# Gelu stage: a ring of eight slices, the second product four slices behind, and VectorE's work on three batches in another order

## The chip, the cores and the metric

The kernel runs on one core of a Trainium2 chip. The core has five engines that run side by side and wait for each other through semaphores: TensorE (PE in the rows; its weight loads are PEld), VectorE (DVE), ScalarE (ACT), GpSimd (POOL) and SyncE (SP), which issues most transfers. The metric is the device time of one execution in microseconds (us). Before the change it is 1944.75 us, the median of 3 runs (1941.92 to 1945.41).

## The reference

The block attends from x to a context and then to itself, runs a Gelu feed-forward layer, adds that to x through a gate, and then routes every token to two of eight experts. The stage that changes is the middle one, from `x1` to the routing (4096 tokens in 8 batches of 512, D = 256, F = 1024):

```python
inter = jax.nn.gelu(x1 @ fi_w + fi_b, approximate=False)      # 256 -> 1024
h = inter @ fo_w + fo_b + x1                                  # 1024 -> 256
h = (h - mean(h)) * rsqrt(var(h) + LN_EPS) * fo_g + fo_be     # layer norm
y = x + tanh(g_xattn) * h
hn = layernorm(y)                                             # and an RMS norm
logits = einsum('bsh,eh->bse', rms_weight * hn_rms, gate_w)
top_w, top_i = top_k(softmax(logits), 2)                      # two experts per token
# the experts' outputs, weighed, are added to y's half of the output
```

Products run as three matmuls on a high and a low part of each float (high*high, high*low, low*high), so each operand is split: ScalarE makes the high part, VectorE or GpSimd subtracts it to make the low part.

## The kernel before

Three phases follow each other: attention, the Gelu stage (`gelu_phase`) and the experts. In the Gelu stage every engine runs `period(i, gelu, first, second, following)` for i = 0 to 9, each period with eight slots s = 0 to 7. Period i does the Gelu work of batch i (`gelu`, i < 8), the norms and the gate of batch i-1 (`first`), the routing of batch i-2 (`second`) and the transposes of batch i+1 (`following`). The order within each engine is written out by hand in these `period` functions; nothing schedules it. "Period 5" below is i = 5. Periods 8 and 9 have no Gelu work and drain what is left.

In slot s of a Gelu period:

- TensorE runs the **first product** of slice s (L1541: 6 matmuls of 512 columns into one of two PSUM banks; it waits until the Gelu of slice s-2 has read that bank). Then it runs the **second product** of slice s-3 (`second_product`, L1507: 12 matmuls of 256 columns that add up over the eight slices in four PSUM banks, `ps_g` banks 2 to 5). In slots 0 to 2 that is still the batch before. Besides, `turn_hn` (slot 1) transposes the hidden rows of batch i-2, the logits product with `gate_hi/gate_lo` (slot 3, 24 matmuls of 8 columns) gives the expert logits, `turn_in` (slots 4 and 6) transposes the next batch, and slot 5 ranks the picks.
- ScalarE applies Gelu to slice s (L1262) and copies it to the high part (L1270). `high_hn`, `output` and `high_in` fill slots 1, 2, 4 and 6.
- The low part of a slice is made by GpSimd for slices 3 and 4 (L1208, `POOL_LO`) and by VectorE for the others (`low_slice`, L1297).
- VectorE further does `low_hn`, `layer_sum` (L1306: four instructions that read the second product out of PSUM), `layer_moments` (L1312 to L1325), `route_to_picks` (L1374 to L1399, a chain of some 20 small instructions from the logits to the two picks of each token), `gated_sum` (L1334), `sum_moments`, `route_to_slots` (L1415 to L1429), `hidden` (L1351) and `low_in`.
- GpSimd further does `residual` (L1144) and `base` (L1149), one instruction each on 128 x 1024 floats, two small powers (`s_root_of`, `y_root_of`), and in slot 7 `scatter` (L1172): eight indirect DMAs that write the rows of batch i-2 to the experts' lists, once `route_to_slots` has their places.

Where these meet: the first second product of a batch (mt = 0) starts the four PSUM banks anew, so it waits for the four `layer_sum` instructions of the batch before (L1516). The first product of the next period waits for both `low_in` (L1535). The high and low slices lie in rings of 4, and ScalarE waits for the second product of the slice four before (L1267, L1269).

Of the kernel before, what the change touches and what calls it, by code (L numbers as in the profile page):

```python
# [4 lines left out]
F32 = mybir.dt.float32  # L5
# [8 lines left out]
P = 128  # L14
# [52 lines left out]
ROUTE_STEPS = 24  # L67
UPS, LAG = 3, 4
# [928 lines left out]
def gelu_phase(nc, ctx, A, scratch):  # L997
# [32 lines left out]
    in_hi = sb("gelu_hi", [P, 4, S], F32R)  # L1030
    in_lo = sb("gelu_lo", [P, 4, S], F32R)
# [21 lines left out]
    BANK = {"hn0": 6, "hn1": 7, "lg": 6, "rank": 6}  # L1053

# [42 lines left out]
    with nc.Block() as block:  # L1097
# [39 lines left out]
        def _(pool):  # L1137
# [60 lines left out]
            def period(i, gelu, first, second, following):  # L1198
                for s in range(KF):
                    if gelu and s == 1:  # L1200
                        residual(i)
                    if first and s == 2:
                        base(i - 1)
                    if first and s == 3:
                        s_root_of(i - 1)
                    if gelu and s in POOL_LO:
                        pool.wait_ge(in_hi_made, i * KF + s + 1)
                        pool.tensor_tensor(in_lo[:, s % 4], gelu_out[:, s % 4],  # L1208
                                           in_hi[:, s % 4].bitcast(F32), ALU.subtract) \
                            .then_inc(lo_pool, 1)  # L1210
                    if first and s == 6:
                        y_root_of(i - 1)
                    if second and s == 7:
                        scatter(i - 2)
# [6 lines left out]
        def _(act):  # L1221
# [29 lines left out]
            def period(i, gelu, first, second, following):  # L1251
                for s in range(KF):
                    if gelu:
                        act.wait_ge(fi_mm, i * KF + s + 1)
                        n, m = i * KF + s - 4, (s - 4) % KF
                        if n >= 0:
                            done = n // KF
                            if m in POOL_LO:
                                act.wait_ge(lo_pool, done * len(POOL_LO) + POOL_LO.index(m) + 1)
                            else:  # L1260
                                act.wait_ge(lo_dve, done * len(DVE_LO) + DVE_LO.index(m) + 1)
                        act.activation(gelu_out[:, s % 4], ps[:, FI + s % 2], ACT.Gelu, bias=fi_col(s)) \  # L1262
                            .then_inc(gelu_made, 1)
                        act.wait_ge(gelu_made, i * KF + s + 1)
                        if n >= 0:
                            if m == KF - 1:
                                act.wait_ge(fo_done, QT * (n // KF + 1))  # L1267
                            else:
                                act.wait_ge(fo_mm, (KF - 1) * (n // KF) + m + 1)  # L1269
                        act.activation(in_hi[:, s % 4], gelu_out[:, s % 4], ACT.Copy) \  # L1270
                            .then_inc(in_hi_made, 1)
# [5 lines left out]
                    if s in (4, 6) and following:  # L1277
                        high_in(i + 1, (s - 4) // 2)
# [4 lines left out]
        def _(dve):  # L1283
# [11 lines left out]
            def low_slice(i, s):  # L1295
                dve.wait_ge(in_hi_made, i * KF + s + 1)
                dve.tensor_tensor(in_lo[:, s % 4], gelu_out[:, s % 4],  # L1297
                                  in_hi[:, s % 4].bitcast(F32), ALU.subtract).then_inc(lo_dve, 1)

            def layer_sum(b):  # L1300
# [3 lines left out]
                for qt in range(QT):  # L1304
                    dve.wait_ge(fo_done, b * QT + qt + 1)
                    dve.tensor_tensor(s_tok[:, qt], ps[:, FO + qt, 0:D], x2_tok[:, b % 3, qt],  # L1306
# [140 lines left out]
            def period(i, gelu, first, second, following):  # L1447
                for s in range(KF):
                    if s == 2:
                        if second:  # L1450
                            for mt in range(KD):
                                low_hn(i - 2, mt)
                        if first:
                            layer_sum(i - 1)
                    if s == 3 and first:
                        layer_moments(i - 1)
                    if s == 4:
                        if second:
                            begun[0] = route_to_picks(i - 2)
                        if first:  # L1460
                            gated_sum(i - 1)
                        if following:
                            low_in(i + 1, 0)
                    if s == 5 and first:
                        sum_moments(i - 1)
                    if s == 6:
                        if second:
                            route_to_slots(i - 2, begun[0])
                        if following:
                            low_in(i + 1, 1)  # L1470
                        if first:
                            hidden(i - 1)
                    if gelu and s in DVE_LO:
                        low_slice(i, s)
# [4 lines left out]
        def _(pe):  # L1479
# [27 lines left out]
            def second_product(b, mt):  # L1507
# [6 lines left out]
                for qt in range(QT):  # L1514
# [3 lines left out]
                    terms = split_products(in_hi[:, mt % 4, c], in_lo[:, mt % 4, c], fo_hi[:, mt],  # L1518
                                           fo_lo[:, mt])
                    for n, (left, right) in enumerate(terms):  # L1520
                        ins = pe.matmul(ps[:, FO + qt, 0:D], left, right, start=mt == 0 and n == 0,
# [9 lines left out]
            def period(i, gelu, first, second, following):  # L1531
                for s in range(KF):
# [11 lines left out]
                    if s < 3 and first:  # L1544
                        second_product(i - 1, KF - 3 + s)
                    if s >= 3 and gelu:
                        second_product(i, s - 3)
# [3 lines left out]
                    if s == 3 and second:  # L1551
# [10 lines left out]
                    if s == 4 and following:  # L1562
# [10 lines left out]
                    if s == 6 and following:  # L1573
# [480 lines left out]
```

## Time and profile before

| | us |
|---|---|
| Median of 3 runs (lowest, highest) | 1944.75 (1941.92, 1945.41) |
| The profiled execution's own time | 1946.28 |
| Its span, from the first to the last instruction | 1944.3 |
| TensorE busy in the span | 1776.3 (91%) |
| VectorE busy in the span | 1392.8 (72%) |
| Periods 2 to 7 of the Gelu stage begin at | 1072.28, 1100.21, 1129.68, 1159.34, 1188.99, 1219.35 |
| Drain (periods 8 and 9), until the experts' phase begins | 1248.42 to 1303.3 |

Times in the rows are us from the span's start. A timeline row gives the start, the length, the engine, the line of the kernel, the operation, what it writes and reads, how many alike follow each other (x4), and in brackets how long the engine sat idle before it and what released it. Matmuls overlap, so the pace of TensorE is read from one start to the next, not from the length of a row.

### The profile page before, as it was taken

To read this page: it belongs to the slowest core of one execution; us is meant where nothing else is said; L and a number is where in the kernel's file an instruction comes from. 1 tells how busy PE (TensorE), PEld (TensorE's weight loads), DVE (VectorE), ACT (ScalarE), POOL (GpSimd) and SP (SyncE) were. 2 spreads that over 40 slices of the span, in tenths; PEclk is the share of its full clock that TensorE was granted. 3 is DMA by queue.
4 is the path that set the end of the run, shared out by engine and by line. 5 is a ranking of instruction groups with operands and counts; after the bars stand their busy time and mean duration, and the time that the engine had idled before them with its cause. 6 is when DMAs were issued, how large, how long until landed. Compare 5 with 4: busy or idle time off the path is not lost. (4 is left out here: it accounts for less than half of the span.)

```text
span 1944.3 us, 36358 instructions
## 1 busy us (share of the span) xinstructions
PE 1776.3 (91%) x12326; PEld 1318.7 (68%) x12326; DVE 1392.8 (72%) x2783; ACT 1226.6 (63%) x2315; POOL 1191.6 (61%) x1107
## 2 busy tenths in 40 slices
PE   3999999999999999999959999815999999999995
PEld 2555555555555555555428988715999999999995
DVE  4888887887888888888815877744666667667662
ACT  2377676776777777767735545405777777777773
POOL 5457554674656655544355566633787777788785
PEclk8799999998999999999988999857999999999998
DMA  6655665546656455565212222226766676667762
GB/s 175 141 114 96 141 141 117 131 104 109 140 126 140 107 125 105 130 137 111 49 68 74 82 74 85 77 84 232 227 213 217 214 227 217 224 205 226 227 215 31
DMA packets 125622, 275.07 MB, mean 141 GB/s; under 512 B 15843, under 2 KB 57955, under 8 KB 125053
## 3 DMA queue, kind: packets, MB, share of 16 engines
q1 hardware_dynamic: 109692, 251.14, 47.0%
q0 software_dynamic: 14304, 18.72, 4.8%
q10 hardware_dynamic: 1440, 2.89, 0.5%
q8 instruction: 98, 1.61, 0.4%
q14 instruction: 88, 0.71, 0.1%
HBM read 196.50 MB, written 75.92 MB: 140 GB/s over the span
## 5 line engine op out<-in xcount | busy, mean ns | idle before, releaser
L714 DVE TENSOR_REDUCE nz<-ps 128x1 f32<-128x512 f32 x1024 | 651.0, 684 | 166.9 <-PE ps L901 164.8
L627 ACT ACTIVATE spare<-ps 128x512 f32<-128x512 f32 x1024 | 571.3, 601 | 266.1 <-PE ps L911 262.0
L1825 POOL TENSOR_TENSOR u_lo<-u_f,u_hi 128x256 fp32r<-128x256 f32 x273 | 377.7, 1394 | 145.8 <-ACT u_hi L1859 144.5
L1931 PE MATMUL ps_e<-x_hi,we_hi 128*128 128x256 f32 x1092 | 312.7, 286 | 4.9 <-DVE we_lo L1745 4.9
L1931 PE MATMUL ps_e<-x_lo,we_hi 128*128 128x256 f32 x1092 | 305.5, 280 | 0.0
L1931 PE MATMUL ps_e<-x_hi,we_lo 128*128 128x256 f32 x1092 | 305.5, 280 | 0.0
L911 PEld LDWEIGHTS ps<-qst,kst 52*128 52x128 f32 x1024 | 101.7, 184 | 278.3 <-ACT spare L627 189.4
L901 PE MATMUL ps<-kst,qst 50*128 50x512 f32 x1024 | 262.5, 441 | 18.1 <-DMA qst<-parts_kept 11.2
L923 PE MATMUL ps<-spare,vaug 128*32 128x512 f32 x2048 | 274.5, 608 | 0.0
L911 PE MATMUL ps<-qst,kst 52*128 52x512 f32 x1024 | 269.0, 502 | 4.8 <-ACT spare L627 3.7
L1785 DVE TENSOR_TENSOR u_f<-ps_e,silu 128x256 f32<-128x256 f32 x273 | 115.1, 422 | 181.4 <-ACT silu L1890 179.4
L1745 DVE TENSOR_TENSOR we_lo<-we_raw,we_hi 128x1792 fp32r<-128x1792 f32 x117 | 236.3, 2021 | 0.7 <-ACT we_hi L1848 0.7
L901 PEld LDWEIGHTS ps<-kst,qst 50*128 50x128 f32 x1024 | 194.9, 309 | 37.4 <-issue 19.3
L1931 PEld LDWEIGHTS ps_e<-x_hi,we_hi 128*128 128x128 f32 x1092 | 207.2, 190 | 5.6 <-issue 5.0
L1931 PEld LDWEIGHTS ps_e<-x_lo,we_hi 128*128 128x128 f32 x1092 | 206.4, 189 | 0.0
L1931 PEld LDWEIGHTS ps_e<-x_hi,we_lo 128*128 128x128 f32 x1092 | 206.2, 189 | 0.0
L1848 ACT ACTIVATE we_hi<-we_raw 128x1792 fp32r<-128x1792 f32 x117 | 198.5, 1699 | 1.1 <-DMA we_raw<-in_experts_w 1.1
L1890 ACT ACTIVATE silu<-ps_e 128x256 f32<-128x256 f32 x273 | 103.1, 378 | 108.0 <-PE ps_e L1931 107.9
L1947 PE MATMUL ps_e<-we_hi,u_hi 128*128 128x256 f32 x546 | 152.4, 279 | 1.3 <-POOL u_lo L1825 1.3
L1947 PE MATMUL ps_e<-we_hi,u_lo 128*128 128x256 f32 x546 | 151.9, 278 | 0.0
L1947 PE MATMUL ps_e<-we_lo,u_hi 128*128 128x256 f32 x546 | 151.5, 277 | 0.0
L1859 ACT ACTIVATE u_hi<-u_f 128x256 fp32r<-128x256 f32 x273 | 112.6, 413 | 44.7 <-DVE u_f L1785 44.7
(225 smaller groups left out, 3568.5 us busy)
## 6 DMA issues: line engine op xcount, KB each, us to landing
we_raw<-in_experts_w SPq DMA_DIRECT2D x117, 896.0 KB, 4.7
parts_kept<-parts SPq DMA_DIRECT2D x64, 512.0 KB, 4.4
kst<-parts_kept SPq DMA_DIRECT2D x192, 128.0 KB, 4.3
qst<-parts_kept SPq DMA_DIRECT2D x192, 128.0 KB, 5.0
x_raw<-xs SPq DMA_DIRECT2D x39, 259.0 KB, 2.8
maxima<-nsplit SPq DMA_DIRECT2D x64, 128.0 KB, 3.3
x<-sum_tok SPq DMA_DIRECT2D x16, 512.0 KB, 2.7
x_tok<-x SPq DMA_DIRECT2D x16, 512.0 KB, 4.0
```

Of the source, the lines that this page charges most:

```text
L627: act.activation(probs[:, e % 8], ps[:, score_bank(e, par)], ACT.Exp, scale=SCALE).then_inc(exp_made, 1)
L714: dve.tensor_reduce(nz[:, g % 2, place:place + 1], ps[:, max_bank(m, par)], AX.X, ALU.max, negate=True).then_inc(max_made, 1)
L901: pe.matmul(ps[:, max_bank(m, par)], queries[:, qt], kst[block, par, pair, :], start=True, stop=True).then_inc(max_mm, 1)
L911: pe.matmul(ps[:, score_bank(e, par)], kst[block, par, pair, kt * P:(kt + 1) * P], qst[block, par, pair, :], start=True, stop=True).then_i ...
L923: ins = pe.matmul(ps[32 * j:32 * j + 32, OUT], vaug[:, par, kt, G * g + j], probs[:, (4 * kt + j) % 8], start=kt == 0, stop=kt == QT - 1, ...
L1745: dve.tensor_tensor(w_lo[:, k, c], w_raw[:, c], w_hi[:, k, c].bitcast(F32), ALU.subtract).then_inc(wlo_made, 1)
L1785: dve.tensor_tensor(u_f[:, q % UPS], ps[:, q % UPS, GR:2 * GR], silu[:, q % UPS], ALU.mult).then_inc(u_made, 1)
L1825: pool.tensor_tensor(u_lo[:, it], u_f[:, q % UPS], u_hi[:, it].bitcast(F32), ALU.subtract).then_inc(ulo_made, 1)
L1848: act.activation(w_hi[:, k, c], w_raw[:, c], ACT.Copy).then_inc(whi_made, 1)
L1859: act.activation(u_hi[:, it], u_f[:, (n * KI + it) % UPS], ACT.Copy) \
L1931: ins = pe.matmul(ps[:, q % UPS, c * GR:(c + 1) * GR], left, right, start=m == 0, stop=m == len(terms) - 1)
L1947: ins = pe.matmul(ps[:, OUT_BANK + GT * k + t, 0:D], left, right, start=it == 0 and m == 0, stop=it == KI - 1 and m == len(terms) - 1)
```

## The change

The rings of the high and low slices get eight places instead of four. The second product runs four slices behind the first instead of three, so that slots 0 to 3 still finish the batch before. ScalarE now waits, before it writes a high slice, for the second product of the same slice of the batch before. VectorE makes its low slice first in each slot. Its order over the slots becomes: `low_hn` in 1, `route_to_picks` in 2, `layer_sum`, `layer_moments` and the first `low_in` in 3, the second `low_in`, `gated_sum` and `sum_moments` in 5, `route_to_slots` in 6 and `hidden` in 7. On TensorE the logits product moves from slot 3 to 2 and the transposes of the next batch from 4 and 6 to 3 and 5; ScalarE's copies of them follow. On GpSimd the two powers move behind the low slices. `fo_bank` only names the bank that was named before.

```diff
+FO_LAG = 4
...
-    in_hi = sb("gelu_hi", [P, 4, S], F32R)
-    in_lo = sb("gelu_lo", [P, 4, S], F32R)
+    in_hi = sb("gelu_hi", [P, KF, S], F32R)
+    in_lo = sb("gelu_lo", [P, KF, S], F32R)
...
+    def fo_bank(qt):
+        return ps[:, FO + qt, 0:D]
...  GpSimd, period
-                    if first and s == 3:
-                        s_root_of(i - 1)
                     if gelu and s in POOL_LO:
                         pool.wait_ge(in_hi_made, i * KF + s + 1)
-                        pool.tensor_tensor(in_lo[:, s % 4], gelu_out[:, s % 4],
-                                           in_hi[:, s % 4].bitcast(F32), ALU.subtract) \
+                        pool.tensor_tensor(in_lo[:, s], gelu_out[:, s % 4],
+                                           in_hi[:, s].bitcast(F32), ALU.subtract) \
                             .then_inc(lo_pool, 1)
-                    if first and s == 6:
+                    if first and s == 5:
+                        s_root_of(i - 1)
+                    if first and s == 7:
                         y_root_of(i - 1)
...  ScalarE, period
-                        if n >= 0:
-                            if m == KF - 1:
-                                act.wait_ge(fo_done, QT * (n // KF + 1))
+                        if i:
+                            if s == KF - 1:
+                                act.wait_ge(fo_done, QT * i)
                             else:
-                                act.wait_ge(fo_mm, (KF - 1) * (n // KF) + m + 1)
-                        act.activation(in_hi[:, s % 4], gelu_out[:, s % 4], ACT.Copy) \
+                                act.wait_ge(fo_mm, (KF - 1) * (i - 1) + s + 1)
+                        act.activation(in_hi[:, s], gelu_out[:, s % 4], ACT.Copy) \
                             .then_inc(in_hi_made, 1)
...
-                    if s in (4, 6) and following:
-                        high_in(i + 1, (s - 4) // 2)
+                    if s in (3, 5) and following:
+                        high_in(i + 1, (s - 3) // 2)
...  VectorE, period
-                    if s == 2:
-                        if second:
-                            for mt in range(KD):
-                                low_hn(i - 2, mt)
+                    if gelu and s in DVE_LO:
+                        low_slice(i, s)
+                    if s == 1 and second:
+                        for mt in range(KD):
+                            low_hn(i - 2, mt)
+                    if s == 2 and second:
+                        begun[0] = route_to_picks(i - 2)
+                    if s == 3:
                         if first:
                             layer_sum(i - 1)
-                    if s == 3 and first:
-                        layer_moments(i - 1)
-                    if s == 4:
-                        if second:
-                            begun[0] = route_to_picks(i - 2)
-                        if first:
-                            gated_sum(i - 1)
+                            layer_moments(i - 1)
                         if following:
                             low_in(i + 1, 0)
-                    if s == 5 and first:
-                        sum_moments(i - 1)
-                    if s == 6:
-                        if second:
-                            route_to_slots(i - 2, begun[0])
+                    if s == 5:
                         if following:
                             low_in(i + 1, 1)
                         if first:
-                            hidden(i - 1)
-                    if gelu and s in DVE_LO:
-                        low_slice(i, s)
+                            gated_sum(i - 1)
+                            sum_moments(i - 1)
+                    if s == 6 and second:
+                        route_to_slots(i - 2, begun[0])
+                    if s == 7 and first:
+                        hidden(i - 1)
...  TensorE, period
-                    if s < 3 and first:
-                        second_product(i - 1, KF - 3 + s)
-                    if s >= 3 and gelu:
-                        second_product(i, s - 3)
+                    if s < FO_LAG and first:
+                        second_product(i - 1, KF - FO_LAG + s)
+                    if s >= FO_LAG and gelu:
+                        second_product(i, s - FO_LAG)
...
-                    if s == 3 and second:
+                    if s == 2 and second:
                         b = i - 2
...
-                    if s == 4 and following:
+                    if s == 3 and following:
                         turn_in(i + 1, 0)
...
-                    if s == 6 and following:
+                    if s == 5 and following:
                         turn_in(i + 1, 1)
```

On VectorE, at the routing of a batch in a middle period, this stands before (L1388 to L1399 end the picks; L1334 is `gated_sum`, and the L1312 behind it `sum_moments`):

```order
L1384 MAX_INDEX idx<-max,logits 128x8 x4
L1388 TENSOR_TENSOR hn_tok<-max 128x4
L1390 CAST chosen_f<-idx 128x8
L1391 CAST hn_tok<-idx 128x4
L1392 COPY running<-running 128x8
L1395 TENSOR_TENSOR onehot<-experts,chosen_f 128x32 x2
L1399 TENSOR_TENSOR picks<-onehot 128x32
L1334 SCALAR_TENSOR_TENSOR gx_tok<-s_tok,s_rstd,gx_tok 128x256 x4
L1312 BN_STATS g_stats<-gx_tok 128x6 x4
```

and after the change (L1392 to L1403 end the picks; L1310 is `layer_sum`; L1316 to L1325 belong to `layer_moments`):

```order
L1388 MAX_INDEX idx<-max,logits 128x8 x4
L1392 TENSOR_TENSOR hn_tok<-max 128x4
L1394 CAST chosen_f<-idx 128x8
L1395 CAST hn_tok<-idx 128x4
L1396 COPY running<-running 128x8
L1399 TENSOR_TENSOR onehot<-experts,chosen_f 128x32 x2
L1403 TENSOR_TENSOR picks<-onehot 128x32
L1310 TENSOR_TENSOR s_tok<-ps_g,x_tok 128x256 x4
L1316 BN_STATS g_stats<-s_tok 128x6 x4
L1318 COPY g_settled<-g_stats 128x1
L1320 BN_AGGR g_mv<-g_stats 128x2 x4
```

The picks of batch i-2 used to stand behind the sums and moments of batch i-1; now they stand in front of the sums.

On GpSimd, from one scatter to the next in a middle period, this stands before (L1208 are the low slices 3 and 4, L1154 and L1159 the powers):

```order
L1172 DMA xs<-hn_tok,slot_now 35072x259 x8
L1144 TENSOR_TENSOR x_tok<-x_tok,row_fo_b 128x1024
L1149 TENSOR_TENSOR gx_tok<-gx_tok,row_fo_be 128x1024
L1154 TENSOR_TENSOR s_rstd<-s_var,neg_half 128x4
L1208 TENSOR_TENSOR gelu_lo<-gelu_out,gelu_hi 128x512 x2
L1159 TENSOR_TENSOR y_rstd<-y_var,neg_half 128x8
L1167 IOTA hn_tok 128x4
L1172 DMA xs<-hn_tok,slot_now 35072x259 x8
```

and after (L1210 are the low slices, L1158 and L1163 the powers):

```order
L1176 DMA xs<-hn_tok,slot_now 35072x259 x8
L1148 TENSOR_TENSOR x_tok<-x_tok,row_fo_b 128x1024
L1153 TENSOR_TENSOR gx_tok<-gx_tok,row_fo_be 128x1024
L1210 TENSOR_TENSOR gelu_lo<-gelu_out,gelu_hi 128x512 x2
L1158 TENSOR_TENSOR s_rstd<-s_var,neg_half 128x4
L1163 TENSOR_TENSOR y_rstd<-y_var,neg_half 128x8
L1171 IOTA hn_tok 128x4
L1176 DMA xs<-hn_tok,slot_now 35072x259 x8
```

`residual`, `base` and the two low slices now follow each other without the power between them; the scatter still stands in front of them.

## Rows read from the trace of the kernel before

**Rows 1.** Windows of two periods, a slow stretch and the drain.

```profile
core 0: us, PE busy (x) PEld busy (x) DVE busy (x) ACT busy (x) POOL busy (x), PEclk, DMA share, GB/s
1100.21:1129.68 29.47, 27.55 (x188) 25.02 (x186) 23.19 (x80) 15.01 (x25) 18.45 (x15) 1.00 0.26 90
...
1159.34:1188.99 29.65, 27.71 (x187) 25.03 (x187) 23.00 (x83) 14.99 (x24) 18.48 (x15) 1.00 0.24 90
...
1206.00:1209.40 3.40, 3.40 (x14) 3.02 (x13) 3.26 (x25) 1.32 (x2) 2.70 (x3) 0.50 0.50 158
1248.42:1303.30 54.88, 16.03 (x106) 14.95 (x104) 24.48 (x115) 6.67 (x13) 28.70 (x29) 0.58 0.22 78
```

**Rows 2.** Waits, 1040 to 1250 us: total us, times, longest us.

```profile
PE ps_g L1521 <- DVE s_tok L1306: 5.0, 4, 1.4
...
PE ps_g L1490 <- DVE g_lo L1286: 2.3, 3, 1.1
```

**Rows 3.** Timeline, TensorE, period 5 (columns as told above).

```profile
1159.34 0.50 PE L1490 MATMUL ps_g<-g_hi,fi_hi 128*128 128x512 f32 x1 [0.59 <-DVE g_lo L1286]
...
1168.83 0.40 PE L1490 MATMUL ps_g<-g_hi,fi_hi 128*128 128x512 f32 x1
...
1171.68 0.36 PE L1521 MATMUL ps_g<-fo_hi,gelu_hi 128*128 128x256 f32 x1 [1.29 <-DVE s_tok L1306]
...
1173.18 0.17 PE L1490 MATMUL ps_g<-gate_hi,hn_hi 128*128 128x8 f32 x1
...
1175.77 0.48 PE L1490 MATMUL ps_g<-g_hi,fi_hi 128*128 128x512 f32 x1
...
1177.24 0.28 PE L1521 MATMUL ps_g<-fo_hi,gelu_hi 128*128 128x256 f32 x1
...
1179.04 0.48 PE L1490 MATMUL ps_g<-g_hi,fi_hi 128*128 128x512 f32 x1
```

**Rows 4.** Timeline, GpSimd, period 5 and the start of 6.

```profile
1159.49 1.04 POOL L1172 DMA_INDIRECT xs<-hn_tok,slot_now  x1 [1.24 <-DVE slot_now L1429]
...
1169.41 2.37 POOL L1144 TENSOR_TENSOR x_tok<-x_tok,row_fo_b 128x1024 f32<-128x1024 f32 x1
1171.74 2.38 POOL L1149 TENSOR_TENSOR gx_tok<-gx_tok,row_fo_be 128x1024 f32<-128x1024 f32 x1
...
1177.95 2.70 POOL L1208 TENSOR_TENSOR gelu_lo<-gelu_out,gelu_hi 128x512 fp32r<-128x512 f32 x2
...
1189.13 1.04 POOL L1172 DMA_INDIRECT xs<-hn_tok,slot_now  x1 [1.25 <-DVE slot_now L1429]
```

**Rows 5.** Timeline, VectorE, period 5.

```profile
1171.10 1.42 DVE L1306 TENSOR_TENSOR s_tok<-ps_g,x_tok 128x256 f32<-128x256 f32 x4 [1.52 <-remote]
1172.44 2.23 DVE L1297 TENSOR_TENSOR gelu_lo<-gelu_out,gelu_hi 128x512 fp32r<-128x512 f32 x1
...
1178.16 0.18 DVE L1375 COPY logits<-ps_g 128x32 f32<-128x32 f32 x1
...
1179.59 1.08 DVE L1388 TENSOR_TENSOR hn_tok<-max 128x4 f32<-128x4 f32 x1
...
1181.37 1.67 DVE L1334 SCALAR_TENSOR_TENSOR gx_tok<-s_tok,s_rstd,gx_tok 128x256 f32<-128x256 f32 x4
...
1185.61 0.68 DVE L1297 TENSOR_TENSOR gelu_lo<-gelu_out,gelu_hi 128x512 fp32r<-128x512 f32 x1
```

**Rows 6.** Timeline, VectorE, in periods 1 and 6.

```profile
1070.89 5.18 DVE L1351 TENSOR_SCALAR hn_tok<-gx_tok,g_mv,y_rstd 128x256 f32<-128x256 f32 x4
...
1209.40 1.26 DVE L1391 CAST hn_tok<-idx 128x4 f32<-128x4 uint32 x1
```

**Rows 7.** Timeline, GpSimd, in the same two places.

```profile
1072.80 2.47 POOL L1149 TENSOR_TENSOR gx_tok<-gx_tok,row_fo_be 128x1024 f32<-128x1024 f32 x1
...
1209.34 1.29 POOL L1208 TENSOR_TENSOR gelu_lo<-gelu_out,gelu_hi 128x512 fp32r<-128x512 f32 x1 [0.30 <-ACT gelu_hi L1270]
```

**Rows 8.** Timeline, ScalarE, period 5.

```profile
1170.95 0.69 ACT L1262 ACTIVATE gelu_out<-ps_g,fi_b 128x512 f32<-128x512 f32 x1 [2.15 <-PE ps_g L1490]
```

More of the change, by code:

```diff
@@ L1296, in low_slice @@
                 dve.wait_ge(in_hi_made, i * KF + s + 1)
-                dve.tensor_tensor(in_lo[:, s % 4], gelu_out[:, s % 4],
-                                  in_hi[:, s % 4].bitcast(F32), ALU.subtract).then_inc(lo_dve, 1)
+                dve.tensor_tensor(in_lo[:, s], gelu_out[:, s % 4],
+                                  in_hi[:, s].bitcast(F32), ALU.subtract).then_inc(lo_dve, 1)
             def layer_sum(b):
@@ L1305, in layer_sum @@
                     dve.wait_ge(fo_done, b * QT + qt + 1)
-                    dve.tensor_tensor(s_tok[:, qt], ps[:, FO + qt, 0:D], x2_tok[:, b % 3, qt],
+                    dve.tensor_tensor(s_tok[:, qt], fo_bank(qt), x2_tok[:, b % 3, qt],
                                       ALU.add).then_inc(sum_made, 1)
@@ L1517, in second_product @@
                     c = slice(qt * P, (qt + 1) * P)
-                    terms = split_products(in_hi[:, mt % 4, c], in_lo[:, mt % 4, c], fo_hi[:, mt],
+                    terms = split_products(in_hi[:, mt, c], in_lo[:, mt, c], fo_hi[:, mt],
                                            fo_lo[:, mt])
                     for n, (left, right) in enumerate(terms):
-                        ins = pe.matmul(ps[:, FO + qt, 0:D], left, right, start=mt == 0 and n == 0,
+                        ins = pe.matmul(fo_bank(qt), left, right,
+                                        start=mt == 0 and n == 0,
                                         stop=mt == KF - 1 and n == len(terms) - 1)
```

## Prediction

> **What bounds the kernel now.** I looked first at the busy time by period. A Gelu period of 29.65 us has TensorE busy for 27.71 us at full clock, VectorE for 23.00 [rows 1]: TensorE sets the pace, and only its idle time can be won. The waits name that idle time: 5.0 us in four waits for the sums of the batch before, 2.3 us in three for the second low part of the next batch [rows 2]. The timeline of period 5 shows both. The last slot before the wait starts its first product at 1168.83; a first product takes 1.47 us (1175.77 to 1177.24), so the second product was due at 1170.30 and came at 1171.68: 1.38 us for the sums; at 1159.34 the period begins 0.59 us late [rows 3]. Without the two, a period would be 29.65 - 1.38 - 0.59 = 27.7 us. The other engines' timelines then tell whether what the change puts in the way fits into 27.7 us.
>
> **What the change removes.** The second product has one more slot, so the sums get a slot in which TensorE does other work, and the second `low_in` comes a slot earlier, beside the Gelu of slots 5 to 7. Both waits go in periods in which VectorE is on time: 2.0 us each. The ring of eight removes a wait of ScalarE that costs TensorE nothing. The number of matmuls, of GpSimd instructions and of VectorE instructions stays; so do the DMAs, and SyncE's loads keep their order. Before the routing and the scatters overlap (periods 2 and 3), I take -2.0 us in all.
>
> **What it puts in the way.** In a middle period the sums of batch i-1 now stand behind the picks of batch i-2, and these wait for the logits product. Count from a period's first matmul, without waits: logits product at 9.49 (1159.34 to 1168.83, its new place, at the end of slot 2), done 2.59 later (1173.18 to 1175.77), at 12.1; then a first product 1.47, a second product with the transposes 1.80 (1177.24 to 1179.04) and a first product 1.47; the sums are needed at 16.8, and 10.9 remain to the period's end [rows 3]. Picks take 3.2 us before (1178.16 to the next instruction at 1181.37), of which 0.9 was a wait (L1388 ran 1.08 us for four columns) [rows 5]. So 2.3 us would do: sums from 14.5 on, in time. The whole question is that 0.9 us wait, and how it grows.
>
> **Why it grows.** L1388 ended at 1180.67, as the two low slices of GpSimd did (1177.95 + 2.70 = 1180.65) [rows 4, 5]. The low slice at 1172.44 took 2.23 instead of 0.68 us, to just past the end of `base` at 1174.12 [rows 4, 5]. In period 1 four instructions of `hidden` lasted 5.18 us, past the end of `base` at 1075.27, and in period 6 a cast of four columns lasted 1.26, to the end of the low slice that had begun 0.06 us before it [rows 6, 7]. So a VectorE instruction of these kinds stands still until a large GpSimd instruction has ended, and when the next GpSimd instruction follows at once, the next VectorE instruction stands still again.
>
> The Trainium skill ("SBUF — State Buffer", Who interferes with whom) gives the same as a rule: VectorE and GpSimd share a port pair as an exclusive lock, and a VectorE instruction with two SBUF inputs contends with a GpSimd instruction that reads SBUF. The trace agrees at L1388 (1.08 us). By that rule alone four of the picks' instructions would be caught (L1388, both L1395, L1399).
>
> Now the places. GpSimd's row after a scatter that begins at S is: `residual` at S + 9.9 (1159.49 to 1169.41), `base` at S + 12.25, to S + 14.6, two low slices to S + 17.3 [rows 4]; the change takes the power between them away, so they run without a gap. VectorE's chain from the start of the sums (E) to the next scatter: sums 1.34 (1171.10 to 1172.44), moments 3.5 (end of the low slice, 1174.67, to 1178.16), then 1181.37 to 1189.13, 7.76, with a `low_in` and a low slice in it, and two more of these, 0.68 each [rows 4, 5]: S' = E + 14.0. TensorE goes on with the first sum at E + 0.36, begins the next period 10.9 later, at E + 11.3, which is S' - 2.7, and ends its logits product 12.1 later, at S' + 9.4. L1388 comes 1.43 later (1178.16 to 1179.59) [rows 5], at S' + 10.8: inside `residual`. The loop holds itself there, since both ends hang on E. The instructions behind L1388 then meet `base` and the low slices. From the last of these ends, 0.7 us remain to the sums (1180.67 to 1181.37) [rows 5]. With one GpSimd instruction waited out, E' is S' + 13.0 and the period TensorE's own 27.7; with two, E' = S' + 15.3 and the period 14.0 + 15.3 = 29.3; with three, 14.0 + 16.65 = 30.65; with four, 14.0 + 18.0 = 32.0. Against 29.65 that is -2.0, -0.35, +1.0 and +2.35 in each of periods 4 to 7. The trace of before never shows the picks against four such instructions in a row; the bounds are none and four. I take three: the two waits of VectorE nearest to this, in `hidden` and at the cast, lost one instruction to each GpSimd instruction [rows 6, 7], and the picks have four or five that can be caught, of which some will fall into gaps.
>
> **The half clock.** With three, TensorE idles E' + 0.36 - (S' - 2.7 + 16.8) = 2.9 us in each of these periods, with four 4.3. A stretch of 3.4 us at a granted clock of 0.50 (the level of 1.2 GHz) stands in period 6 [rows 1], behind such a wait and the small logits matmuls; it costs 1.7 us. I take one or two more of them: +2.
>
> **The drain.** The picks of batch 6 now go before the sums of batch 7, and the logits product before the last second product. VectorE's chain thus starts behind 2.6 us of logits product rather than beside it, less one second product (1.5) that stood before it: +1.1, in a stretch of 54.88 us of which TensorE is busy for 16.03, so that nothing hides it [rows 1]. The bounds are 0, if VectorE's chain had been late for another reason, and 3.5, if the picks also wait out one `base` (2.38) there [rows 4]. I take +2.
>
> **Sum.** 4 x 1.0 - 2 + 2 + 2 = +6 on the profiled execution's own 1946.3 us (span 1944.3 and 2.0 around it): 1952.3. That execution stands 1.5 above the median of the runs, so 1951.
>
> **Rivals.** *The picks slip through* (faster): if tiny instructions mostly escape, or if the scatter starts 1 us later than I count or the logits come 1 us sooner, at most `residual` is waited out, and the periods fall to 27.7. For it speaks that L1388 alone was held among the picks of period 5 [rows 5], and that the margin at S' + 10.8 is below 1 us to the front of `residual`; against it, that behind this margin four GpSimd instructions stand in a row, 7.4 us long. 4 x -2.0 - 2, the half-clock stretch of period 6 gone (-1.7), drain 0 to +1: about -11, 1934.
>
> *Four are waited out* (slower still): as in `hidden`, each GpSimd instruction from `residual` to the second low slice takes one of the picks' instructions. A late report ends at the same place: the Gelu of the third slice began at 1170.95, 2.1 us after TensorE had gone on to the slot behind it at 1168.83 [rows 3, 8], and the sums came after 1.52 us of waiting at 1171.10 [rows 5], both some 11.5 us after the scatter began at 1159.49. If the logits' report, at S' + 9.4, is held as long, the picks meet `base` and both low slices and end no sooner. 4 x 2.35 - 2 + 5 of half clock + 3: +15, 1960. (The Trainium skill's rule on two inputs, told above, would give this case too.)
>
> *Two are waited out*: the sums' wait only changes its cause. 4 x -0.35 - 2 + 2: -1.4, 1943.
>
> **How the numbers follow.** Three: 0.29 (its own range 1947 to 1956); four: 0.23; two: 0.17; at most one: 0.31. A change of 0.2%, 3.9 us, is about what can be told from none. Slower by more holds the case of four and most of that of three, and a little of two with a bad drain: 0.51. Faster by more is the case of at most one: 0.30. Within: 0.19. The range reaches from the full gain, 1933, to four with a second half-clock stretch in each of two periods, 1963.
>
> **What would show it.** Right: L1392 (the L1388 of before), L1395, L1399 and L1403 last over 1 us in periods 4 to 7, each to the end of a GpSimd instruction; TensorE waits in slot 4 for `s_tok` 2 us and more; the periods' starts lie 30 to 31 us apart; the waits for `g_lo` are gone; more half-clock stretches. Wrong: picks of 2.3 to 3.2 us, periods under 28.5 us, no wait in slot 4.

## The result: slower, 1964.9 us, and the profile after

The changed kernel took 1964.93 us (median of 11 runs, 1958.29 to 1972.57) against 1945.41 for the kernel before in 11 runs beside it: a ratio of 1.0083, 95% interval 1.0066 to 1.0101. Ratios and intervals here come from all runs of both kernels; they are not the quotients of the medians (1.0100 here). Run again on another occasion it took 1961.18, ratio 1.0089 (1.0068 to 1.0111). The prediction was 1951 (1933 to 1963): the direction is right, the size is less than half of what came. The first median lies 2 us above the range, the second within it.

The profiled execution took 1967.35 (span 1965.4), 21.07 more than that of before. The Gelu stage, from the first matmul of batch 0 to the experts' first instruction, lasted 289.93 (1034.34 to 1324.27) instead of 275.82 (1027.49 to 1303.31): +14.1. It also began 6.85 later; that is not the change, since in the second profile of the same kernel it began at 1026.87 and lasted 290.8.

The windows of periods 2 to 6 and of the drain (columns as in [rows 1]):

```profile
1077.79:1106.69 28.90, 27.47 (x189) 25.10 (x187) 24.06 (x73) 15.02 (x25) 10.68 (x7) 1.00 0.17 56
1106.69:1141.91 35.22, 29.96 (x188) 27.19 (x187) 27.69 (x83) 15.00 (x25) 18.85 (x16) 0.90 0.23 76
1141.91:1173.26 31.35, 29.07 (x188) 26.40 (x187) 25.68 (x83) 15.01 (x25) 18.32 (x16) 0.95 0.25 85
1173.26:1204.61 31.35, 29.03 (x188) 26.27 (x187) 25.69 (x83) 14.99 (x25) 18.32 (x16) 0.95 0.26 85
1204.61:1235.94 31.33, 29.07 (x188) 26.21 (x187) 25.58 (x83) 15.00 (x25) 18.32 (x16) 0.95 0.20 69
...
1268.90:1324.27 55.37, 18.65 (x118) 17.39 (x116) 24.63 (x122) 6.68 (x13) 29.61 (x31) 0.61 0.21 77
```

Period 3 lost most, 35.22 against 29.47 [rows 1]; periods 4 to 6 took 31.3. TensorE's wait for the sums tripled, the answer to the 5.0 us in four of [rows 2] (waits, 1040 to 1270 us: total, times, longest); the five are 5.3 us in period 3, 1.7 to 1.8 in each of periods 4 to 6 and 4.9 in period 7. Its wait for `g_lo` at a period's start is gone:

```profile
PE ps_g L1522 <- DVE s_tok L1310: 15.4, 5, 5.3
```

VectorE in period 4. L1392 is the subtraction of four columns that was L1388 before [rows 5], L1310 the sums, L1433 the last step before a scatter:

```profile
1155.48 5.29 DVE L1392 TENSOR_TENSOR hn_tok<-max 128x4 f32<-128x4 f32 x1
1160.69 0.16 DVE L1394 CAST chosen_f<-idx 128x8 f32<-128x8 uint32 x1
...
1161.46 1.42 DVE L1310 TENSOR_TENSOR s_tok<-ps_g,x_tok 128x256 f32<-128x256 f32 x4
...
1175.24 0.17 DVE L1433 CAST slot_now<-slot_f 128x8 uint32<-128x8 f32 x1
```

GpSimd at the same time, the answer to [rows 4]:

```profile
1144.86 1.04 POOL L1176 DMA_INDIRECT xs<-hn_tok,slot_now  x1 [1.25 <-DVE slot_now L1433]
...
1154.79 2.39 POOL L1148 TENSOR_TENSOR x_tok<-x_tok,row_fo_b 128x1024 f32<-128x1024 f32 x1
1157.13 2.38 POOL L1153 TENSOR_TENSOR gx_tok<-gx_tok,row_fo_be 128x1024 f32<-128x1024 f32 x1
1159.46 1.27 POOL L1210 TENSOR_TENSOR gelu_lo<-gelu_out,gelu_hi 128x512 fp32r<-128x512 f32 x1
1161.75 1.28 POOL L1210 TENSOR_TENSOR gelu_lo<-gelu_out,gelu_hi 128x512 fp32r<-128x512 f32 x1 [1.02 <-ACT gelu_hi L1274]
```

One VectorE instruction stood still from 1155.48 to 1160.77, through `residual`, `base` and the first low slice (which ended at 1160.73), and went on in GpSimd's wait of 1.02 us. What came behind it took its usual time. Then the sums, and with them TensorE in slot 4:

```profile
1158.66 0.47 PE L1491 MATMUL ps_g<-g_hi,fi_hi 128*128 128x512 f32 x1
...
1162.03 0.36 PE L1522 MATMUL ps_g<-fo_hi,gelu_hi 128*128 128x256 f32 x1 [1.74 <-DVE s_tok L1310]
```

The second product was due 1.47 after 1158.66 and came 1.90 late. In period 3 the second low slice followed without a gap, and L1392 waited out four; first VectorE, then GpSimd:

```profile
1120.24 7.28 DVE L1392 TENSOR_TENSOR hn_tok<-max 128x4 f32<-128x4 f32 x1
```

```profile
1120.35 2.39 POOL L1148 TENSOR_TENSOR x_tok<-x_tok,row_fo_b 128x1024 f32<-128x1024 f32 x1
1122.70 2.35 POOL L1153 TENSOR_TENSOR gx_tok<-gx_tok,row_fo_be 128x1024 f32<-128x1024 f32 x1
1125.02 2.47 POOL L1210 TENSOR_TENSOR gelu_lo<-gelu_out,gelu_hi 128x512 fp32r<-128x512 f32 x2
```

In period 7 it was four again:

```profile
1249.51 6.49 DVE L1392 TENSOR_TENSOR hn_tok<-max 128x4 f32<-128x4 f32 x1
```

### The profile page after: what moved, and what is told of

Its sections match the earlier page's. It is cut to its first block and busy times, and to the rows that moved or that the text cites. A ratio compares the mean times of both kernels' runs of the same rounds, so it can differ in the third digit from the quotient of the medians.

```text
span 1965.4 us, 36354 instructions
## 1 busy us (share of the span) xinstructions
PE 1788.4 (91%) x12326; PEld 1324.8 (67%) x12326; DVE 1404.2 (71%) x2783; ACT 1227.4 (62%) x2315; POOL 1187.7 (60%) x1107
```

## The experiments

The theory is that GpSimd's row (`residual`, `base`, low slices, now without a gap) holds VectorE's picks, these hold the sums, and the sums TensorE. The rivals: the ring, the lag and TensorE's order cost the time by themselves, or the scatter does. "Stage" is the length of the Gelu stage in the run's profile (before 275.8, changed 289.9).

| | median us | ratio to before (95%) | stage |
|---|---|---|---|
| e1 additions on one column | 1930.97 | 0.995 (0.992, 0.9981) | 262.4 |
| e2 picks behind the sums | 1956.47 | 1.005 (1.0021, 1.0079) | 289.3 |
| e3 gaps in GpSimd's row | 1953.29 | 1.0049 (1.0025, 1.0072) | 285.1 |
| e4 subtraction behind the picks | 1968.18 (one run) | | 293.1 |
| e5 additions inside the scatter | 1947.21 | 0.9989 (0.9965, 1.0014) | 272.3 |
| e6 before, additions inside the scatter | 1935.79 | 0.9945 (0.9922, 0.9969) | 266.9 |
| e7 power back in the row | 1953.69 | 1.0041 (1.0016, 1.0066) | 282.2 |
| e8 before, ring and lag alone | 1944.65 | 0.9986 (0.9963, 1.001) | 274.8 |
| e9 before, powers late alone | 1956.75 | 1.0072 (1.0045, 1.01) | 283.5 |
| e10 before, ring, lag, additions inside the scatter | 1934.54 | 0.9946 (0.9923, 0.997) | 268.8 |

**e1: the row taken away.**

```diff
-                pool.tensor_tensor(x2_tok[:, b % 3], x2_tok[:, b % 3], row("fo_b"), ALU.add) \
+                pool.tensor_tensor(x2_tok[:, b % 3, :, 0:1], x2_tok[:, b % 3, :, 0:1], row("fo_b")[:, :, 0:1], ALU.add) \
```

and `base` alike. The run leaves out the additions on the other 255 of 256 columns.

> Leaves out the addition of fo_b and fo_be on 255 of 256 columns, so residual and base are a few tenths of a us instead of 2.39 and 2.38. In the changed kernel's trace L1392, a subtraction of 4 columns, lasts 5.29 to 7.28 us in periods 3 to 7, to the end of GpSimd's row residual, base, low slice (and the second low slice in periods 3 and 7). Theory A (the row holds VectorE's picks, and these hold the sums and TensorE): L1392 waits out at most the two low slices, under 2.7 us, the sums start 4.5 us earlier after a scatter begins, periods 4 to 6 fall from 31.35 to 27.7 to 28.6, TensorE's wait in slot 4 is under 1 us; the time falls from 1964.9 by 4 to 5 us in period 3 and by about 3 in each of periods 4 to 7: 1943 to 1950, or less with the half clock gone. Rival B (the ring of eight, the lag of four or TensorE's order cost the time, the stall only fills a wait): periods stay at 31, 1960 to 1968. Rival C (the scatter itself, its DMAs or a late report hold VectorE): L1392 still lasts 5 us, 1960 to 1968.

L1392 took 0.17 in all batches, TensorE never waited for the sums, and a middle period was TensorE's work and nothing else:

```profile
1144.81 0.17 DVE L1392 TENSOR_TENSOR hn_tok<-max 128x4 f32<-128x4 f32 x1
```

```profile
1158.49:1185.74 27.25, 27.25 (x188) 25.08 (x187) 21.66 (x83) 15.02 (x25) 14.16 (x16) 1.00 0.27 98
```

The ring, the lag, the order and the scatter were all there; only the two additions were gone. The stage is 27.5 shorter than the changed kernel's. Rivals B and C fall; the gain is larger than expected. That the run also moves less data (rival B' of e5) is answered by e6, which keeps both additions whole and has periods of 27.2.

**e2: the picks back behind the sums**, on VectorE alone.

```diff
-                    if s == 2 and second:
-                        begun[0] = route_to_picks(i - 2)
...
+                    if s == 4 and second:
+                        begun[0] = route_to_picks(i - 2)
```

> VectorE's picks go back behind the sums and moments (slot 4), all else stays as changed: ring of eight, second product four behind, TensorE's order, GpSimd's order. Theory A: the sums no longer stand behind a held instruction, so TensorE's wait in slot 4 (15.4 us in five waits) falls under 3 us in all; what is held by GpSimd's row is then an instruction of the moments, behind the sums, and costs TensorE only through the scatter; periods 28 to 30, 1935 to 1948. Rival B (the ring, the lag and TensorE's order cost the time): 1958 to 1968 with VectorE's old order too.

The waits for the sums did go, all of them, but another took their place:

```profile
PE ps_g L1571 <- DVE picks L1403: 12.1, 6, 2.6
```

The ranks (slot 5) now wait for picks that come late: with the second product four slices behind, VectorE itself stood idle for 26.7 us in seven waits for its end before it could take the sums. So 1956 lies between the theories, and tells only that the picks have no good place behind the sums in this order.

**e3: gaps.** GpSimd waits for its own result behind each of the four.

```diff
+                        pool.wait_ge(res_made, i + 1)
...
+                        pool.wait_ge(base_made, i)
...
+                        pool.wait_ge(lo_pool, i * len(POOL_LO) + POOL_LO.index(s) + 1)
```

> GpSimd waits for its own result behind residual, base and each low slice, so its row has short gaps; nothing else changes. Theory A1 (a held VectorE instruction gets its turn only when GpSimd's row has a gap): L1392 ends with residual, about 2 us after it began instead of 5.3, and what comes behind it either slips through the gaps or is held one instruction for each GpSimd instruction as the prediction counted; the sums start 0 to 4 us earlier after a scatter begins, periods 27.7 to 31, 1940 to 1965. Theory A2 (the turn goes by the end of a GpSimd instruction by itself, and L1392 has to wait for something else that ends with the row): L1392 still lasts 5 us, 1960 to 1970.

VectorE and GpSimd in period 4 (L1395 is the changed kernel's L1392, L1402 its L1399, L1406 its L1403):

```profile
1146.80 1.73 DVE L1395 TENSOR_TENSOR hn_tok<-max 128x4 f32<-128x4 f32 x1
1148.45 0.16 DVE L1397 CAST chosen_f<-idx 128x8 f32<-128x8 uint32 x1
...
1148.78 2.36 DVE L1402 TENSOR_TENSOR onehot<-experts,chosen_f 128x32 f32<-128x32 f32 x2
1151.18 1.21 DVE L1406 TENSOR_TENSOR picks<-onehot 128x32 bf16<-128x32 f32 x1
```

```profile
1146.10 2.39 POOL L1148 TENSOR_TENSOR x_tok<-x_tok,row_fo_b 128x1024 f32<-128x1024 f32 x1
1148.57 2.43 POOL L1153 TENSOR_TENSOR gx_tok<-gx_tok,row_fo_be 128x1024 f32<-128x1024 f32 x1
1151.07 1.27 POOL L1212 TENSOR_TENSOR gelu_lo<-gelu_out,gelu_hi 128x512 fp32r<-128x512 f32 x1
```

A gap of 0.08 us (1148.49 to 1148.57) ended L1395's stand, so A1 holds in this row. But the next instruction was then held by `base`, and the one behind it by the low slice: three instructions for three. This is the picture that the prediction had drawn for a row without gaps; there it is one instruction for the whole row, with about the same end.

**e4: which operations are held.** L1392 moved behind L1403, the end of the picks.

```diff
-                link(dve.tensor_tensor(hn_tok[:, k, :, GAP], max8[:, :, 0], max8[:, :, 1],
-                                       ALU.subtract))
...
                 dve.tensor_tensor(picks[:, :, :], onehot[:, 0], onehot[:, 1], ALU.add) \
                     .then_inc(picks_made, 1)
+                link(dve.tensor_tensor(hn_tok[:, k, :, GAP], max8[:, :, 0], max8[:, :, 1],
+                                       ALU.subtract))
```

> L1392 (two operands in SBUF, 4 columns) moves behind the last instruction of the picks; the first instruction that meets GpSimd's row is now a cast of 8 columns with one operand. Theory A with two operands: the two casts and the copy last 0.16 us each and pass, the first onehot (two operands) lasts about 4.5 us. Theory A with any small operation from SBUF to SBUF: the first cast lasts 5 us. In both the sums come as late as before and the time stays at 1958 to 1972. Rival D (L1392 waits for the scatter's DMAs, which read hn_tok, the tensor that L1392 writes): the casts to chosen_f and the onehots pass at once, the second cast, which also writes hn_tok, lasts 4 to 5 us.

```profile
1155.18 5.03 DVE L1392 CAST chosen_f<-idx 128x8 f32<-128x8 uint32 x1
1160.13 0.16 DVE L1393 CAST hn_tok<-idx 128x4 f32<-128x4 uint32 x1
```

```profile
1158.90 1.27 POOL L1210 TENSOR_TENSOR gelu_lo<-gelu_out,gelu_hi 128x512 fp32r<-128x512 f32 x1
```

A cast with one operand is held as long, to the end of the first low slice (1160.17), and it does not write `hn_tok`: two operands in SBUF are no condition, and the scatter's reads of `hn_tok` (rival D) are not the cause.

**e5: the same additions elsewhere.** `residual` of the next batch goes behind the second, `base` of the running one behind the fifth of a scatter's eight DMAs (in periods without a scatter both go into slot 7).

```diff
+                    if n in between:
+                        between[n]()
                     pool.indirect_dma_start(
...
+                        if following:
+                            between[2] = lambda: residual(i + 1)
+                        if gelu:
+                            between[5] = lambda: base(i)
```

> The changed kernel with residual and base moved ahead: residual of the next batch behind the second, base of the running batch behind the fifth of the eight DMAs of a scatter, both whole. GpSimd then has no row residual, base, low slice behind the scatter. In the run with one-column additions VectorE sits idle there (four waits of 0.5 to 1.9 us between a scatter's start and the logits), and TensorE went at 27.25 us a period. Theory A (the row and its place are the whole loss): residual holds at most one low slice that TensorE needs four slots later, base ends before the logits come, L1392 lasts 0.2 us, TensorE does not wait in slot 4, periods 3 to 7 take 27.2 to 28.0; 1929 to 1938. Rival A' (the additions only find other victims: low slices and hn_lo come late, the logits with them): periods 28.5 to 29.5, 1940 to 1947. Rival B' (one-column additions were fast for another reason, such as less SBUF traffic): above 1950.

TensorE's wait for the sums is gone and the stage is 17.7 shorter than the changed kernel's, but 9.8 longer than e1's, and 1947 is at the edge of A'. The additions found other victims: `residual`, 1171.68 to 1174.10, held the low slice ahead of `hn_lo`, and TensorE waited for `hn_lo` (1.1 us), hidden rows (2.5) and `g_lo` (2.1).

```profile
1172.21 2.45 DVE L1309 TENSOR_TENSOR gelu_lo<-gelu_out,gelu_hi 128x512 fp32r<-128x512 f32 x1 [0.71 <-ACT gelu_hi L1282]
```

**e6: the same move in the kernel before**, with the diff of e5.

> The kernel before (ring of four, lag of three, picks behind the sums) with residual and base moved in the same way, behind the second and the fifth DMA of a scatter. It tells what the change is worth once the row is out of the way. If the ring, the lag and the new order are worth what the waits of before said (1.38 and 0.59 us a period): periods of 28.5 to 29.5 here, 1938 to 1945, 5 to 10 us above the changed kernel with the same move. If they are worth nothing: the same time as that kernel within 3 us.

1935.8, faster than either kernel, at TensorE's own pace through three of its periods (the expectation of e10 says four, which was a miscount):

```profile
1160.06:1187.26 27.20, 27.20 (x188) 25.04 (x187) 24.14 (x84) 14.90 (x25) 19.27 (x15) 1.00 0.27 98
```

Both expectations miss: the ring, the lag and the new order are worth less than nothing there, since the changed kernel with the same move (e5) is 11 us slower. TensorE's waits for the sums and for `g_lo`, which the change set out to remove, are gone here too, without the change: they were the row's doing.

**e7: a gap by the power**, back between `base` and the low slices.

```diff
+                    if first and s == 3:
+                        s_root_of(i - 1)
...
-                    if first and s == 5:
-                        s_root_of(i - 1)
```

> The changed kernel with the first power (s_root) back between base and the low slices, where it waits for the moments and so opens a gap in GpSimd's row behind base. Theory A with the loop of the prediction: L1392 is held to the end of base, 14.7 us after a scatter's start instead of 15.9 (17.6 in periods 3 and 7), the sums come at 15.4, and with the 14.75 us from the sums to the next scatter that the changed kernel's trace shows a period is 30.1 instead of 31.35; 1.2 us less in each of periods 4 to 6 and 2.5 in 3 and 7, or some 8 in all: 1953 to 1960. Rival B: no change, 1960 to 1968. Rival E (the low slices, now later, become the wait): 1965 or more.

L1392 and GpSimd in a steady period:

```profile
1175.12 4.09 DVE L1392 TENSOR_TENSOR hn_tok<-max 128x4 f32<-128x4 f32 x1
```

```profile
1164.55 1.04 POOL L1176 DMA_INDIRECT xs<-hn_tok,slot_now  x1 [1.24 <-DVE slot_now L1433]
...
1176.80 2.37 POOL L1153 TENSOR_TENSOR gx_tok<-gx_tok,row_fo_be 128x1024 f32<-128x1024 f32 x1
...
1194.69 1.04 POOL L1176 DMA_INDIRECT xs<-hn_tok,slot_now  x1 [1.24 <-DVE slot_now L1433]
```

Held to 1179.21, the end of `base` (1179.17); the sums began at 1179.91, 15.36 after the scatter, and the next scatter 14.78 after them: 30.14. The loop gave 15.4 and 30.1.

**e8: the ring and the lag alone**, in the kernel before (the indices and ScalarE's wait as in the change).

```diff
-                    if s < 3 and first:
-                        second_product(i - 1, KF - 3 + s)
+                    if s < 4 and first:
+                        second_product(i - 1, KF - 4 + s)
```

> The kernel before with the ring of eight and the second product four slices behind, nothing else: VectorE's, GpSimd's and ScalarE's order, the places of the logits product and of the transposes stay as before. Theory A (the new order of the picks is what costs, the ring and the lag are harmless): TensorE's waits for the sums (5.0 us in four) go, the late second low_in stays, 1938 to 1946. Rival B (the ring and the lag cost by themselves): 1950 to 1968.

1944.65, no difference that can be measured. TensorE's waits for the sums were gone, but the stage is only 1.1 us shorter: in its periods 2 to 7 it now waited 3.1 us in two for the picks (0.8 in one before), and still 2.7 in four for `g_lo`. Theory A; rival B falls a second time, for the ring and the lag.

**e9: the powers alone**, in the kernel before.

```diff
-                    if first and s == 3:
-                        s_root_of(i - 1)
...
+                    if first and s == 5:
+                        s_root_of(i - 1)
-                    if first and s == 6:
+                    if first and s == 7:
                         y_root_of(i - 1)
```

> The kernel before with nothing but the two powers behind the low slices. residual, base and the first low slice then follow each other without a gap, but the sums (read from PSUM) are in front of the picks. Theory A (the row without a gap holds whatever small operation from SBUF meets it): the low slice of VectorE that lasted 2.23 us, to the end of base, now lasts to the end of the first or second of GpSimd's low slices, 3.5 to 5 us, the moments and the next scatter come 1.5 to 2.5 us later, periods of 30.5 to 32 instead of 29.65; 1950 to 1958. Rival (the power's place is harmless while the picks stand behind the sums): 1943 to 1948.

1956.75: the place of the two powers costs 0.72% by itself. The low slice of 2.23 us in [rows 5], VectorE and then GpSimd:

```profile
1178.25 6.48 DVE L1297 TENSOR_TENSOR gelu_lo<-gelu_out,gelu_hi 128x512 fp32r<-128x512 f32 x1
```

```profile
1178.21 2.42 POOL L1144 TENSOR_TENSOR x_tok<-x_tok,row_fo_b 128x1024 f32<-128x1024 f32 x1
1180.58 2.36 POOL L1149 TENSOR_TENSOR gx_tok<-gx_tok,row_fo_be 128x1024 f32<-128x1024 f32 x1
...
1182.88 1.29 POOL L1206 TENSOR_TENSOR gelu_lo<-gelu_out,gelu_hi 128x512 fp32r<-128x512 f32 x1
1186.24 1.28 POOL L1206 TENSOR_TENSOR gelu_lo<-gelu_out,gelu_hi 128x512 fp32r<-128x512 f32 x1 [2.07 <-ACT gelu_hi L1270]
```

Held from the row's start until it broke off at 1184.17, longer than expected; the moments came late, the picks behind them too, and TensorE waited 9.7 us in five for the picks. So the row also costs time where the picks stand behind the sums. The stage is 7.7 longer than before; e7, which puts the first power back into the changed kernel, took 7.7 off. By these two runs about half of the change's 14.1 us is the powers' place.

**e10: ring and lag with e6's move**, the diffs of e8 and e5 together.

> The kernel before with the ring of eight, the lag of four, and residual and base in the scatter (behind the second and the fifth DMA). With the ring of four the same move gave 1935.8, with four of its periods at 27.2, TensorE's own pace. Theory A: the ring and the lag have nothing left to take away there; 1931 to 1938. If the longer lag lets the rest of the periods run without a wait: 1926 to 1931.

1934.5, level with e6: nothing left to gain. The ring and the lag cost nothing there either, so the 11 us between e5 and e6 lie in the rest of the change: the orders of VectorE and TensorE or the powers' place, which no run tells apart.

**e11: the changed kernel again.**

> The changed kernel once more, unaltered, on this chip. Its Gelu stage, from the first matmul of batch 0 to the first instruction of the experts, took 289.9 us in its first trace and 275.8 in that of the kernel before; the stage began at 1034.3 there and at 1027.5 before, and at 1024.4 to 1034.5 in the other traces. If the stage alone is the change's doing: again 288 to 292 in the stage, any start between 1024 and 1035, and a time of 1958 to 1968. If the later start belongs to the change too: a start of 1032 or later again.

1961.18, the stage 290.8, its start 1026.87: the stage alone is the change's doing. The medians differ by 19.5 and 16.4 where the stages differ by 14.1 and 15.0. By the ratios, 0.83% and 0.89% are 16 and 17 us. Why there are 1.4 to 5.4 us more than in the stage stays open; the stage's start differed by 12 us from profile to profile.

## Why the prediction was right, and where it was short

The mechanism was the predicted one in its course: the picks stand still in GpSimd's row, the sums come late, TensorE waits in slot 4, and the loop holds itself there. Three GpSimd instructions in periods 4 to 6 is the case chosen, but the count is luck in part: it was chosen because some picks would fall into gaps, and it came out because GpSimd waited 1.02 us for ScalarE in front of its second low slice. Where it did not wait, in periods 3 and 7, it was four. Against the sum, in us:

| term | predicted | measured in the two profiles |
|---|---|---|
| before period 2 | 0 | -1.3 |
| periods 2 and 3 | -2 | +6.7 (64.12 against 57.40) |
| periods 4 to 6 | +3 | +4.4 (94.03 against 89.67) |
| period 7 and drain | +1 and +2 | +4.4 (88.33 against 83.96) |
| half clock | +2 | inside the periods |
| sum | +6 | +14.1 |

*The step that failed* is "Before the routing and the scatters overlap (periods 2 and 3), I take -2.0 us in all". Period 3 is not before the overlap: its picks stand behind the first scatter (which began at 1109.80) and met the whole row, four instructions; TensorE waited 5.3 us there. Of the +6.7, some 2.9 are the half clock behind that wait. That term is off by 8.7; the rest of the sum is right to within 1 us, in part because errors cancel: the -1.3 before period 2 is no gain (44.79 us before, 44.77 in e11). Period 2 did not gain either: it took 28.90 instead of 27.93. TensorE waited there 1.4 us for the hidden rows, which the change makes a slot later; two of their four instructions stood still, one through `residual` and one through `base` (1079.43 to 1084.32).

*One instruction to each GpSimd instruction* was the wrong picture for this row: one VectorE instruction waits for the row's end. Of the signs, L1392 came; L1395, L1399 and L1403 were never held (0.23 us at most). The end is nearly the same, so the term stood, but the remedy differs: by this picture fewer instructions in the picks would not help (no run tried it), and a break in the row does (e7). The picture was rightly read from `hidden` [rows 6, 7]; the last section shows where that place differs. The forecast's bounds "none and four" held, at four in periods 3 and 7.

*The loop* was good: the sums at S + 16.65 predicted, 16.60 measured (1144.86 to 1161.46); from there to the next scatter 14.0 predicted, 14.75 measured (1161.46 to 1176.21), and 31.35 is their sum. The 0.75 is the term that made periods 4 to 6 longer than 30.65. It is about the wait of VectorE for ScalarE in front of the second `low_in`, which the sum had left out:

```profile
1168.43 0.69 DVE L1290 TENSOR_TENSOR g_lo<-ps_g,g_hi 128x512 fp32r<-128x512 f32 x1 [0.78 <-ACT g_hi L1228]
```

The "E + 0.36" at which TensorE goes on was misread: 1171.10 to 1171.68 [rows 3, 5] is 0.58, and 0.57 was measured (1161.46 to 1162.03).

*The half clock* was counted beside the periods. Each of periods 3 to 7 has a stretch of it. In periods 3 and 7 it stands behind the long wait and has a price, some 2.9 and 1.6 us of TensorE's work by the busy times below. In periods 4 to 6 it stands in front of the wait and only shortens that, which is why TensorE waits 1.7 us there and not the 2.9 forecast (windows as in [rows 1]; a granted clock of 0.50 is the level of 1.2 GHz):

```profile
1127.73:1134.56 6.83, 5.78 (x21) 5.23 (x22) 5.93 (x23) 0.28 (x1) 1.21 (x1) 0.50 0.27 77
1155.04:1158.45 3.41, 3.41 (x17) 3.22 (x16) 3.38 (x6) 1.32 (x2) 3.41 (x2) 0.50 0.67 205
1257.20:1260.65 3.45, 3.38 (x14) 3.24 (x15) 3.38 (x15) 0.00 (x0) 0.46 (x1) 0.53 0.02 5
```

*The late report* did not come: VectorE took the logits 0.18 us after TensorE had gone on to the next product (1185.19 to 1185.37). The rule of the Trainium skill that I had weighed ("SBUF — State Buffer", Who interferes with whom), on two SBUF inputs, was read too narrowly: a cast with one was held 5.03 us (e4). The same section counts casts among what can take the shared pair; the trace agrees with that.

## What to carry to other kernels

Look at GpSimd's large instructions as a row: what VectorE lost here hung not on their sum but on whether GpSimd waited between them and on what VectorE had in line at that moment, and it went with whether a scatter stood directly in front of the row. A small power that waits for its input between two of them may be what lets VectorE through; moving the two powers out cost 12 us here (e9; 7.7 in the stage). When a wait of the bound engine is removed by a new order, recompute the loop from its first turn, not from the steady state, and ask first whether the wait was ever about the order: here moving two additions (e6) gave 11 us, and the new order none.

## What was not expected of the hardware

Behind a scatter, one VectorE instruction waited out GpSimd's row, 7.28 us at most. A gap of 0.08 us in that row was enough for VectorE to finish the held instruction and to start three more (e3: casts at 1148.45 and 1148.52, a copy at 1148.59).

But a row without a gap does not always hold to its end. In period 1 of the kernel before, ahead of the first scatter, `residual` ran straight into `base` (its end 1072.85, `base` from 1072.80 [rows 7]), and VectorE got one instruction through at the border, so that two were held, one each (the first two of the four in [rows 6]):

```profile
1070.45 2.40 POOL L1144 TENSOR_TENSOR x_tok<-x_tok,row_fo_b 128x1024 f32<-128x1024 f32 x1
```

```profile
1070.89 2.11 DVE L1351 TENSOR_SCALAR hn_tok<-gx_tok,g_mv,y_rstd 128x256 f32<-128x256 f32 x1
```

```profile
1072.92 2.50 DVE L1351 TENSOR_SCALAR hn_tok<-gx_tok,g_mv,y_rstd 128x256 f32<-128x256 f32 x1
```

The kind of instruction does not decide it: a low slice of VectorE got through at that border in period 0 of the kernel before (1047.41 to 1049.23) and was held for 6.48 us behind a scatter (e9). In the Gelu stages of the thirteen traces a held VectorE instruction met 109 such borders between two GpSimd instructions. Where the row stood directly behind a scatter's DMAs it stayed held at 57 of 59; where GpSimd had waited before the row it got through at 50 of 50. Why the scatter makes this difference stays open; no run was made for it.

Some operations went on at their usual length inside the row: the index search (e3: four of 0.16 us from 1146.20, beside `residual`), the sums out of PSUM and `bn_stats` (e2: 1.42 us at 1184.54 and 1.39 at 1185.88, beside `base` from 1184.10 to 1186.50 and the low slice behind it).
